# Reordering the first FFN, the handover and the attention items of a macaron layer

**Profile.** The page is one execution under the profiler, slowest core; times in us unless marked ns, Lnnn a source line. Parts: engine busy times, 40 slices in busy tenths (PEclk is TensorE's granted clock), DMA queues, the critical chain, the costliest instruction groups (busy, mean ns, idle before and its releaser), DMA issues.

```text
span 1418.3 us, 20529 instructions
## 1 busy us (share of the span) xinstructions
PE 1362.8 (96%) x6784; PEld 1101.6 (78%) x6784; DVE 1135.0 (80%) x2038; ACT 876.3 (62%) x2336; POOL 663.4 (47%) x524
## 2 busy tenths in 40 slices
PE   6987799999999999999999999999999999998998
PEld 5776577787778778787878777778887888877887
DVE  6677788888888888888888888888888888886664
ACT  5644466666666666666676666666766666666451
POOL 0004266555655565546555655565556555660000
PEclk9999999999999999999999999999999999999999
DMA  6001122222222222222222222222222222220011
GB/s 229 15 31 45 37 52 66 74 58 52 67 75 61 53 68 75 60 53 67 75 60 53 67 75 60 52 64 75 58 51 68 75 60 52 68 52 1 31 45 46
DMA packets 49577, 85.99 MB, mean 61 GB/s; under 512 B 7616, under 2 KB 8512, under 8 KB 49472
## 3 DMA queue, kind: packets, MB, share of 16 engines
q1 hardware_dynamic: 49472, 84.68, 22.0%
HBM read 38.52 MB, written 4.19 MB: 30 GB/s over the span
## 4 chain that ended last, share of the span: by engine, by line
PE 87%; DVE 8%; ACT 3%; issue 1%; DMA 0%; SPq 0%; DVEq 0%; ACTq 0%
PE ps L382 15%; PE ps L384 14%; PE ps L383 14%; PE ps L482 12%; PE ps L508 12%; PE ps L483 11%; PE ps L522 4%; DVE qT L927 2%; PE ps L515 2%; ACT qT L674 2%; PE ps L491 1%; DVE bn L779 1%; PE ps L388 1%; PE ps L437 1%; DVE x L887 1%
## 5 line engine op out<-in xcount | busy, mean ns | idle before, releaser
L482 PE MATMUL ps<-xT_hi,codes 128*128 128x512 f32 x768 | 329.0, 428 | 11.0 <-DVE vT L927 3.1
L927 DVE SCALAR_TENSOR_TENSOR qT<-ps,qks,qT 128x512 f32<-128x512 f32 x384 | 287.6, 749 | 56.1 <-ACT qT L674 28.5
L483 PE MATMUL ps<-xT_lo,codes 128*128 128x512 f32 x768 | 303.3, 395 | 0.0
L681 ACT ACTIVATE probs<-ps,nmax 128x128 f32<-128x128 f32 (+1 forms) x512 | 207.9, 422 | 113.0 <-DVE nmax L954 113.0
L1066 POOL TENSOR_TENSOR qT<-qT,cosq 128x512 f32<-128x512 f32 x128 | 165.6, 1294 | 233.6 <-DMA swap<-qT 233.4
L382 PE MATMUL ps<-w_hi,oT_hi 128*128 128x512 f32 (+1 forms) x544 | 228.8, 421 | 2.5 <-DVE oT_lo L813 2.5
L482 PEld LDWEIGHTS ps<-xT_hi,codes 128*128 128x128 f32 x768 | 144.7, 188 | 95.8 <-ACT qT L674 35.6
L597 ACT ACTIVATE oT_hi<-ps 128x512 fp32r<-128x512 f32 (+1 forms) x144 | 86.0, 597 | 209.9 <-PE ps L384 172.7
L384 PE MATMUL ps<-w_lo,oT_hi 128*128 128x512 f32 (+1 forms) x544 | 212.8, 391 | 0.0
L383 PE MATMUL ps<-w_hi,oT_lo 128*128 128x512 f32 (+1 forms) x544 | 212.4, 390 | 0.0
L1066 POOL TENSOR_TENSOR kT<-kT,cosk 128x512 f32<-128x512 f32 x32 | 41.4, 1295 | 354.6 <-DMA swap<-kT 354.6
(11 more groups left out here) (97 smaller groups left out, 2438.6 us busy)
## 6 DMA issues: line engine op xcount, KB each, us to landing
swap<-qT SPq DMA_DIRECT2D x256, 128.0 KB, 2.3
raw<-qkv_codes SPq DMA_DIRECT2D x48, 256.0 KB, 2.9
raw<-o_codes SPq DMA_DIRECT2D x32, 256.0 KB, 2.9
scl<-o_scales SPq DMA_DIRECT2D x32, 256.0 KB, 3.3
swap<-kT SPq DMA_DIRECT2D x64, 128.0 KB, 2.3
out<-x SPq DMA_DIRECT2D x8, 512.0 KB, 2.8
x<-x_in SPq DMA_DIRECT2D x1, 2560.0 KB, 13.2
qT<-f_weights SPq DMA_DIRECT2D x8, 256.0 KB, 6.2
```

Of the source, the lines that this page charges most:

```text
L482: pe.matmul(to, codes[:, u, c, :], xT_hi[:, duo, c, :], start=True, stop=False, skip_group_check=True)
L483: pe.matmul(to, codes[:, u, c, :], xT_lo[:, duo, c, :], start=False, stop=True, skip_group_check=True).then_inc(p_done, 1)
L681: mm = act.activation(probs[:, at:at + w], s_ps[:, at:at + w], ACT.Exp, bias=nmax[:, t, h:h + 1], accum_out=rsum[:, t, h:h + 1])
L927: dve.scalar_tensor_tensor(out=to, in0=bank_of((n, c)), scalar=scale_of(n, c), in1=to, op0=ALU.mult, op1=ALU.add).then_inc(ev_done, 1)
```

**Timings so far.**

- time, median of 3 runs: 1419.49 us (1418.47 to 1419.97)
- profiled execution, its own time: 1420.14 us
- its span in the profile: 1418.3 us
- TensorE busy: 1362.8 us, 96%
- VectorE busy: 1135.0 us, 80%
- ScalarE busy: 876.3 us, 62%
- GpSimd busy: 663.4 us, 47%
- TensorE's share of the chain that ended last: 87%

**Reference program.**

```python
x = x + 0.5 * ffn(layernorm(x))
x = x + attention(layernorm(x))
x = x + 0.5 * ffn(layernorm(x))

def ffn(x):        # x is 2048 x 512
    base = x @ base_W.T
    top_vals, top_idx = top_k(x @ gate_W.T, 2)          # 28 experts
    gate = scatter(softmax(top_vals), top_idx)
    h = einsum('nd,erd->ner', x, lora_A) * (gate * 2)[:, :, None]    # rank 8
    return base + einsum('ner,eor->no', h, lora_B)

def attention(x):  # 32 query heads, 8 key/value heads, head size 128
    q, k, v = x @ dequant(q), x @ dequant(k), x @ dequant(v)   # 4 bit codes, a scale per 128 rows
    q, k = rope(q), rope(k)
    p = softmax(causal(q @ k.T / sqrt(128)))
    return (p @ v) @ dequant(o)
```

**Modification.** Swaps: SyncE sends the swap of each early unit before the output codes. Rotations: GpSimd waits, for each early unit, until the gate of the next position is done. FFN: the gate's steps and the root's steps run one after the other on VectorE and are no longer taken in turn; ScalarE does the gate's exponential before the root; a pair is handed on with one transposition of both tiles into two banks. Handover: the scores of item 0 come before the first three units; the last pair is normalised in item 0 and handed on in item 1. Items: TensorE does both output projections of the item before, then unit a, the value transposes (into a bank of the scores), unit b, the probability transposes, unit c; the last chunk of a and the first of b go to the two banks of `y_ps`; ScalarE and VectorE follow that order. Cut to its core:

```diff
 def bank_plan():
...
     ring = itertools.cycle((HT, RING, GE))
-    order = [(n, c) for n in FIRST for c in range(DC)]
+    for n in FIRST:
+        for c in range(DC):
+            put((n, c), next(ring))
     for i in range(ITEMS):
         for k, n in enumerate(units_of(i)):
             if n is not None:
-                order += [(n, c) for c in range(DC)]
-            if k == 0 and i % 2 == 0:
-                order.append((None, i // 2))
-    for x in order:
-        put(x, next(ring))
+                for c in range(DC):
+                    lent = {(0, DC - 1): 0, (1, 0): 1}.get((k, c))
+                    if lent is None:
+                        put((n, c), next(ring))
+                    else:
+                        plan[n, c], before[n, c] = lent, None
...
+        xh2 = sb("xh2", [P, 2 * D])
-        xh2 = qT[:, 1, 1:3, :].rearrange("p h t -> p (h t)")
+        vt_ps = ps[:, 2048:2560]
-        xt_ps, xt2_ps = ps[:, 2048:3072], ps[:, 3072:3584]
+        xt_ps, xt2_ps = ps[:, 2048:3072], ps[:, 3072:4096]
...
 SyncE
-            for h in range(RAWS):
-                piece("o", 0, h)
-            for r in FIRST_ROPED:
-                swap_halves(r)
+            for k, p in enumerate(sorted(EARLY)):
+                for r in roped(EARLY[p]):
+                    swap_halves(r)
+                if k < RAWS:
+                    piece("o", 0, k)
+            for r in roped(FIRST):
+                swap_halves(r)
...
 TensorE, FFN position
                 if phase == 0 and not first:
                     pe.wait_ge(xh2_done, p)
                     if p > 1:
-                        handed(pe, 2 * p - 3)
-                    tile_transposes(xt2_ps, 0)
+                        handed(pe, p - 2)
+                    early_read(phase, p - 1, 0)
+                    early_read(phase, p - 1, 3)
+                    transposes(xt2_ps, xh2).then_inc(xt2_done, 1)
...
-                if phase == 0 and not first:
-                    handed(pe, 2 * p - 2)
-                    tile_transposes(xt2_ps, 1)
...
 TensorE, unit
                 for c in range(DC):
                     bank_free(pe, (n, c))
+                    if BANK[n, c] < 2:
+                        if i:
+                            pe.wait_ge(acc_done[BANK[n, c]], i)
+                        else:
+                            pe.wait_ge(upd_done, PAIRS)
...
 TensorE, p_transposes
                 pe.wait_ge(norm_done[0], i + 1)
+                if i % 2 == 0:
+                    pe.wait_ge(vl_done, i // 2 + 1)
+                elif i == LAST_HANDED:
+                    handed(pe, PAIRS - 1)
...
 TensorE, item
                 if i:
                     out_project(i - 1, 0)
+                    out_project(i - 1, 1)
                 if a is not None:
-                    unit(a)
+                    unit(a, i)
                 if i % 2 == 0:
                     value_transposes(i // 2)
-                if i:
-                    out_project(i - 1, 1)
+                elif i == LAST_HANDED:
+                    pe.wait_ge(xh2_done, PAIRS)
+                    pe.wait_ge(exp_done[0], i + 1)
+                    pe.wait_ge(exp_done[1], i + 1)
+                    transposes(xt_ps, xh2).then_inc(xt2_done, 1)
                 if b is not None:
-                    unit(b)
+                    unit(b, i)
                 p_transposes(i)
...
 TensorE, handover
-            for n in FIRST:
-                unit(n)
             for t in range(HALVES):
                 scores(0, t)
-            pe.wait_ge(xh2_done, PAIRS)
-            pe.wait_ge(upd_done, PAIRS)
-            for t in range(2):
-                tile_transposes(y_ps[t], t)
+            for n in FIRST:
+                unit(n)
...
 ScalarE, FFN position
+                act.wait_ge(gap_done, n)
+                act.activation(egap[:, :], gap[:, :], ACT.Exp).then_inc(egap_done, 1)
                 if ahead or behind:
                     root(c, 0 if ahead else 2, 4 if behind else 2)
-                if not last:
-                    act.wait_ge(gap_done, n)
-                    act.activation(egap[:, :], gap[:, :], ACT.Exp).then_inc(egap_done, 1)
-                if ahead or behind:
                     act.wait_ge(nmr_done, c + 1)
...
 ScalarE, item
-                exps(i, 0, range(REP))
...
+                if i:
+                    exps(i, 0)
+                    normalise(i, 0)
+                    exps(i, 1)
                 if a is not None:
                     first_chunk(a)
-                exps(i, 1, range(REP))
+                normalise(i, 1)
...
 VectorE, FFN position
                 if not last:
                     gates(n)
-                in_turn(*([gate_steps(n)] * (not last) + [root_steps(c, lo, hi)] * chain))
+                    gate_steps(n)
+                if chain and not last:
+                    root_steps(c, lo, hi)
...
 VectorE, item
-                row_max(i, 1)
-                inverse(i, 0)
-                if i == 0:
-                    for t in range(2):
-                        hand_on(2 * PAIRS - 2 + t, y_ps[t])
-                if a is not None:
-                    chunks(a)
-                if i:
-                    accumulate(i - 1, 0)
-                inverse(i, 1)
-                if i == 0:
-                    for h in range(RAWS, REP):
-                        dequant("o", 0, h)
+                if i:
+                    add_mask(i, 1)
+                    inverse(i, 0)
+                    row_max(i, 1)
+                    accumulate(i - 1, 0)
                 for kind, g, k in ready_in(i):
                     dequant(kind, g, k)
+                if i:
+                    inverse(i, 1)
+                    accumulate(i - 1, 1)
+                if a is not None:
+                    chunks(a)
                 if i % 2 == 0:
...
-                if i:
-                    accumulate(i - 1, 1)
...
                 for k in range(3):
                     p_lo(i, k)
-                out_lo(i, 0)
...
+                if i == 0:
+                    root_steps(PAIRS + 2, 2, 4)
                 if c is not None:
                     chunks(c)
+                out_lo(i, 0)
+                if i == 0:
+                    for h in range(RAWS, REP):
+                        dequant("o", 0, h)
                 if not last:
+                    add_mask(i + 1, 0)
                     row_max(i + 1, 0)
                 out_lo(i, 1)
...
 GpSimd
-            for r in FIRST_ROPED:
+            for p in sorted(EARLY):
+                pool.wait_ge(hg_done, p + 2)
+                for r in roped(EARLY[p]):
+                    rotate(r)
+            for r in roped(FIRST):
                 rotate(r)
```

More of the change, by code:

```diff
@@ L70 @@
 GE, HT, RING = 2, 3, 7
+LAST_HANDED = 1
 def bank_plan():
@@ L263, in bank_free, with read_out @@
         def bank_free(eng, x):
[L265 to L270, removed]
+            if BEFORE[x] is not None:
+                read_out(eng, *BEFORE[x])
+        def read_out(eng, n, c):
+            if c == 0:
                 eng.wait_ge(ev0_done, n + 1)
@@ L273, in bank_free, with handed, pair_T @@
                 eng.wait_ge(ev_done, 3 * n + c)
[L275 to L280, removed]
+        def handed(eng, p):
+            eng.wait_ge(xT_done, p + 1)
+        def pair_T(xT, p):
+            return xT[:, p // 2, :, (p % 2) * S:(p % 2 + 1) * S].rearrange("p c (t q) -> p t c q", t=2)
         def features(n):
@@ L294, in scale_of, with roped @@
             return qks[:, at:at + 1]
-        def roped_of(i):
-            return [ROPED * (n // UNITS) + n % UNITS for n in units_of(i) if n is not None and n % UNITS != V]
-        FIRST_ROPED = [ROPED * (n // UNITS) + n % UNITS for n in FIRST_UNITS if n % UNITS != V]
+        def roped(units):
+            return [ROPED * (n // UNITS) + n % UNITS for n in units if n is not None and n % UNITS != V]
         block = ctx.enter_context(nc.Block())
@@ L365, in _ @@
             for i in range(ITEMS):
-                for r in roped_of(i):
+                for r in roped(units_of(i)):
                     swap_halves(r)
@@ L400, in early_read @@
                 if phase == 0 and p in EARLY:
-                    pe.wait_ge(ev_done, 3 * EARLY[p][-1] + c)
+                    read_out(pe, EARLY[p][-1], c)
             def gate_lora(phase, p):
@@ L470, in first_transposes, with unit @@
                 transposes(xt_first[phase], xh[phase]).then_inc(xt_done, 1)
-            def unit(n):
+            def unit(n, i=0):
                 j, u = divmod(n, UNITS)
@@ L477, in unit @@
                 if g == 0:
-                    handed(pe, 4 * duo + 3)
+                    handed(pe, 2 * duo + 1)
+                for p in EARLY:
+                    if n == EARLY[p][0]:
+                        handed(pe, p - 1)
+                if n == FIRST[0]:
+                    handed(pe, PAIRS - 2)
                 for c in range(DC):
                     bank_free(pe, (n, c))
+                    if BANK[n, c] < 2:
```

(187 more changed lines are left out.)

17 lines of the change are left out of this document (removed).

**Forecast.** TensorE was taken to set the end wherever the change acts. With the FFN positions nearly even, 10 us gained in the items and 2 us at their start, 1419.5 - 10 - 2 = 1407.5 us, range 1394 to 1425 us.

**Effect.** The edit cost 1.2% of the run time.

| | before | after |
|---|---|---|
| time, median | 1419.72 us | 1436.99 us (1435.41 to 1438.09) |
| ratio to before | | 1.0123, 95% interval 1.0105 to 1.0140 |
| span of the profiled execution | 1418.3 us | 1435.2 us |

A forecast was written before the change was run, and what follows sets the result against it.

The forecast's parts named there:

- the FFN positions: First FFN: holding the rotations frees the gate chain but puts them on the root steps; counted as nearly even.
- the freed gate chain: FFN positions: gate steps no longer slowed by rotations (a two-column VectorE step lasts 1.18 us beside one); no separate gain given.
- The strongest way to the other side: Root-step stalls +16 us, ring -8, late output weight and value split +5: 1432 us; chance of slower 0.26.
- The items: Attention items: two lent banks remove chunk waits, less new waits; net 0.15 us from each of 64 items, 10 us gained.
- a term of 0.1 to 0.3 us: Even items: the probability transposes now wait for the value split, perhaps 0.1 to 0.3 us.
- The start of the items: Handover to the first items: earlier scores and last pair fill some of 19.1 us idle, most given back; 2 us gained.

**Why the prediction was wrong.**

**The cause of the outcome.** In the first FFN's positions (one pair of token tiles each) VectorE computes the gate and then the root, six short steps of the layer norm that ScalarE needs before it can normalise the pair for TensorE. GpSimd's rotations, held until the gate was done, fell exactly on those root steps. In each of four positions three or four of the six, on two to four columns, grew from 0.16 us to between 1.13 and 1.27 us, the normalised pair came later, and TensorE waited 3.8 to 5.4 us for it. With the hold moved from the gate's end to the root's end, one line and nothing else, the kernel took 1417.7 us instead of 1437.0.

**The step that failed: the FFN positions, counted as "nearly even".** The prediction saw the mechanism (held rotations fall on the root steps, four of them at about 1 us, ScalarE waits, four positions instead of two) and then set it against the freed gate chain as equal. It was +12.3 us: from one position's last LoRA matmul to the next, positions 4 and 5 took 6.3 and 5.9 us more than before, position 6 took 1.8 us less and position 7 2.3 us more. The two sides were not alike. Before, the gate had made TensorE wait noticeably in two late positions, 6.2 and 1.7 us; after, all four late positions waited for the pair, 17.9 us together. Putting the rotations behind the root took the waits for the pair in six positions from 20.4 to 7.0 us, 13.4 us less. The kernel gained 19.3, and part of the rest is the clock: from 85 to 145 us it was granted at 0.85 in the changed kernel and 1.00 with the later hold (0.91 in the kernel before), because after waits of some 4 us matmuls ran at the lower level, 1.2 instead of 2.4 GHz (0.43 us from start to start instead of 0.23). The prediction priced waits and no clock. The strongest way to the other side that it named began with TensorE stalled by 4 us in each of four positions, and that stall is what happened; its sum came to 1432 us.

**The items, counted as -10 us.** An item is one key/value head and one sequence of attention, with three units of projections, a, b and c. Lending two banks did remove the bank waits at unit a and most of those at unit b, and the stretches that end at an odd item fell by 0.27 us. But those that end at an even item rose by 0.24 us. The probability transposes now wait there for the values' low part, 13.7 us over 32 items, where the value transposes had waited 6.8 us before, and the wait for a bank went on to unit c of the odd item before: a chunk starts 0.52 us after the matmul ahead of it, when VectorE has read out unit b. The prediction had the first as a term of 0.1 to 0.3 us, and no wait at unit c. Over the 57 items from item 2 to item 59 the net gain was 1.2 us, or 0.02 us an item, where the prediction took 0.15.

**The start of the items, counted as -2 us.** It was +4.2: the stretch up to item 0's transposes fell by 5.3 us as hoped, and the next two items lost 9.6. There the trace has waits of TensorE of 2.6 us for the fourth output weight, which comes late, 3.1 us for the sum of item 0 into the residual, and 0.9 us for the last pair, and item 1's transposes ran at the lower clock. Preparing the fourth weight earlier left the time at 1437.3 us, so that one is not the cause by itself. With the rotations held until the root's end the two items lost 7.4 us instead of 9.6; how the rest divides stays open.

**What the other parts are worth.** With the hold behind the root, all else of the change comes out even (ratio to before 0.9998, 0.9985 to 1.0011). With gate and root taken in turn again and the root ahead of the gate's exponential on ScalarE, under the same hold at the gate, the kernel took 1410.9 us, 0.5% below before. There the root is done 0.2 us before the gate's last step begins, so the hold keeps the rotations off both. The hold at the gate is part of the fastest of these kernels, and the serial order (gate, then root) part of the one that came out even; only together do they put the rotations where the wait ends last. Without any hold, in the serial order, the kernel took 1428.9 us: 7.9 us of waits for the gate and 7.6 for the pair.

**What to carry to other kernels.**

Holding back an engine that slows another one need not remove the contention, it can merely move it: before choosing the release point, list which steps of the slowed engine follow it, and hold until the last short step that others wait for. Steps that look free are dear ones to expose: here one of 0.16 us took as long as about one operation of the other engine (1.26 us) when it was blocked. When a forecast has two opposite terms on the same engine, work both out position by position before calling them even, and add the clock to any wait of some microseconds on TensorE.

**What the runs showed of the hardware.**

A blocked VectorE step is not idle in the profile: the two-to-four-column root steps that met a rotation are shown as 1.13 to 1.27 us busy, and as 0.15 to 0.17 us without one. VectorE's busy share was 80% before and after, so the contention can be seen only in the duration of single instructions. It doesn't strike every step: with the rotations held until the root's end, the hidden part's low split, with one operand in PSUM, took 0.69 us while a rotation ran, and in the positions without rotations it took 0.69 us as well.

The Trainium skill's page "SBUF — State Buffer", section "Who interferes with whom", says that a VectorE instruction with two SBUF inputs contends with a GpSimd instruction that reads SBUF, and one with at most one SBUF input (outside certain modes) does not. The traces agree for most steps: the slowed multiplications of two tensors read both operands from SBUF (1.13 to 1.27 us against 0.16), the split that kept its 0.69 us reads one from PSUM. One slowed root step has a single SBUF input, a multiplication and addition with constants (1.18 us in a late position of the kernel before, 1.19 us in position 4 after the change); whether it ran in one of the excepted modes, no run here shows.

A long wait of TensorE costs more than its length. After the waits of 4.27, 5.42 and 3.78 us for the pair the following eight transposes took 1.97 us, after waits of 1.3 us they took 1.09. Waits that come close together can do the same: without any hold, a wait of 1.93 us for the gate and then one of 1.28 us for the pair, 1.3 us of matmuls apart, were followed by eight transposes of 1.97 us, at a granted clock of 0.50.
